# Attention scores, masks and the first feed-forward layer as 32-row tiles of the array, in a window attention, linear attention and expert kernel

## The diff under test

The queries are kept once, unpadded, from one activation a half instead of four. Each score product contracts over the 32 rows of its group alone. Scores are made in even steps for two units at once, of groups g and g+1 and the same four windows, products of the two alternating, each unit in its own bank; odd steps make none. The units' order and the places of their outputs follow. The probabilities get a fourth buffer. The masks are copied to the first rows of every group and their products use 32 rows, and the hidden layer's products use the 32 rows of their group. The hidden layer's output has a buffer of its own instead of the queries'.

```diff
--- before.py
+++ after.py
@@ -103,8 +103,6 @@
     c.add("headmask", HEADS)
     c.add("qscale", GROUPS)
     c.add("vmask", 2)
-    c.add("maskq", 3 * WTOK)
-    c.add("maskk", 3 * HEADS * WTOK)
     early = c.n
     c.add("cost", KEYS)
     c.add("sint", KEYS)
@@ -119,11 +117,14 @@
     late = c.n
     c.add("headsel", BLOCKS * 128)
     c.add("expsel", EXPERTS * 128)
-    return c, early, late
+    turned_once = c.n
+    c.add("maskq", 3 * WTOK)
+    c.add("maskk", 3 * HEADS * WTOK)
+    return c, early, late, turned_once
 
 
 WEIGHTS, W_EARLY, W_KEPT = weight_columns()
-CONSTS, C_EARLY, C_KEPT = const_columns()
+CONSTS, C_EARLY, C_KEPT, C_RAW = const_columns()
 
 
 def plan_banks(fills):
@@ -177,6 +178,17 @@
         steps.append(("out", j))
     steps.append(("store",))
     return steps
+
+
+def unit_of(u):
+
+    return 2 * (u // 2 % 2) + u % 2, u // 4
+
+
+def mask_of(t, j, g, wc):
+
+    low, right = g == GROUPS - 1 and j == 1, wc == WCOLS - 1
+    return {(True, False): 0, (False, True): 1, (True, True): 2}.get((low, right)) if t == 1 else None
 
 
 def window_fills():
@@ -328,17 +340,17 @@
         xw = sb("xw", [128, QTOK])
         rs = sb("rs", [128, 2, HALF])
         xh = sb("xh", [128, 2, 2 * HALF])
-        qs = sb("qs", [128, 2, GROUPS, HALF])
+        qs = sb("qs", [128, 2, HALF])
         ks = sb("ks", [128, 2, HALF])
         kbd = sb("kbd", [128, 2, WCOLS, HEADS, WTOK])
         vbd = sb("vbd", [2 * WTOK, 2, WCOLS * GROUPS * 2, 18])
         mx = sb("mx", [PAIRQ, 2, 2 * HEADS])
-        pr = sb("pr", [PAIRQ, 3, 2 * HEADS * WTOK])
+        pr = sb("pr", [PAIRQ, 4, 2 * HEADS * WTOK])
         pts = sb("pts", [2 * WTOK, 2, 4, PAIRQ])
         rz = sb("rz", [PAIRQ, 32])
         o = sb("o", [PAIRQ, PAIRS, GROUPS * CH])
         ot = sb("ot", [128, 2, HALF])
-        hs = qs[:, 0, :, :]
+        hs = sb("hs", [128, GROUPS, HALF])
 
         xl = sb("xl", [128, QTOK])
         lrs = sb("lrs", [128, 2, HALF])
@@ -367,7 +379,9 @@
         yf = lxh
         yo = sb("yo", [TILE, GROUPS, TILES * CH])
 
-        qbias = sb("qbias", [128, 2, GROUPS])
+        qbias = sb("qbias", [128, 2, 1])
+        masks = sb("masks", [128, 3 * WTOK * (1 + HEADS)])
+        maskq, maskk = masks[:, 0:3 * WTOK], masks[:, 3 * WTOK:]
         bias = sb("bias", [128, 2, 6])
         wsa = sb("wsa", [128, 2, FEAT], BF16)
         wsb = sb("wsb", [96, 2, FEAT], BF16)
@@ -376,7 +390,7 @@
         identb = sb("identb", [TILE, TILE], BF16)
 
         scratch = qf[:, :, :].rearrange("p u n -> p (u n)")
-        raw_w, raw_c = WEIGHTS.n - W_KEPT, CONSTS.n - C_KEPT
+        raw_w, raw_c = WEIGHTS.n - W_KEPT, C_RAW - C_KEPT
 
         def raw(name):
             a, n = WEIGHTS.at[name]
@@ -405,7 +419,7 @@
         e_ready, k_ready, gs_ready, ms_ready, kb_ready = sem("e_ready"), sem("k_ready"), sem("gs_ready"), sem("ms_ready"), sem("kb_ready")
         q_ready, dt_ready, r_ready, qn_ready = sem("q_ready"), sem("dt_ready"), sem("r_ready"), sem("qn_ready")
         yt_ready, xl_updated = sem("yt_ready"), sem("xl_updated")
-        setup_step, bias_placed = sem("setup_step"), sem("bias_placed")
+        setup_step, bias_placed, masks_placed = sem("setup_step"), sem("bias_placed"), sem("masks_placed")
         split_step, split_ready = sem("split_step"), sem("split_ready")
         split_placed = [sem(f"split_placed{g}") for g in range(GROUPS)]
         rsplit_step, rsplit_ready = sem("rsplit_step"), sem("rsplit_ready")
@@ -545,10 +559,13 @@
             sp.dma_start(cst[:, 0:C_EARLY], consts[:, 0:C_EARLY]).then_inc(packs_early, 16)
             sp.dma_start(xin[:, :, :], x_tok[0]).then_inc(x_loaded, 16)
             sp.dma_start(wts[:, 0:W_EARLY], weights[:, 0:W_EARLY]).then_inc(packs_early, 16)
+            at, _ = CONSTS.at["maskq"]
+            for g in range(GROUPS):
+                sp.dma_start(masks[32 * g:32 * g + 32, :], consts[0:32, at:at + 3 * WTOK * (1 + HEADS)]).then_inc(masks_placed, 16)
             sp.dma_start(wts[:, W_EARLY:], weights[:, W_EARLY:W_KEPT]).then_inc(packs_late, 16)
             sp.dma_start(scratch[:, 0:raw_w], weights[:, W_KEPT:]).then_inc(packs_late, 16)
             sp.dma_start(cst[:, C_EARLY:], consts[:, C_EARLY:C_KEPT]).then_inc(packs_late, 16)
-            sp.dma_start(scratch[:, raw_w:raw_w + raw_c], consts[:, C_KEPT:]).then_inc(packs_late, 16)
+            sp.dma_start(scratch[:, raw_w:raw_w + raw_c], consts[:, C_KEPT:C_RAW]).then_inc(packs_late, 16)
 
             sp.wait_ge(setup_dve, 3)
             for part in range(PARTS):
@@ -605,6 +622,7 @@
             last.then_inc(setup_pe, 1)
             pe.wait_ge(setup_dve, 4)
             pe.wait_ge(bias_placed, 16 * PARTS)
+            pe.wait_ge(masks_placed, 16 * GROUPS)
             ident = C("ident")
 
             def window(n, s):
@@ -668,34 +686,40 @@
                         last.then_inc(w_fill(("v", t, j, v)), 1)
                 elif kind == "scores":
                     _, t, j, u = s
-                    if u < UNITS:
-
-                        g = u // 2
+                    if u < UNITS and u % 2 == 0:
+
                         if u == 0:
                             pe.wait_ge(qs_ready, nth(n, 4, 2 * t + j))
                             pe.wait_ge(kbd_ready, nth(n, 4, 2 * t + j))
-                        bank = w_claim(pe, n, ("s", t, j, u))
+                        banks = [w_claim(pe, n, ("s", t, j, u + e)) for e in range(2)]
+                        last = [None, None]
                         for pp in range(2):
                             for m in range(2):
-                                wc = 4 * (u % 2) + 2 * pp + m
-                                dst = bank[64 * m:64 * m + WTOK, pp * HEADS * WTOK:(pp + 1) * HEADS * WTOK]
-                                low, right = g == GROUPS - 1 and j == 1, wc == WCOLS - 1
-                                cut = t == 1 and (low or right)
-                                last = mm(dst, qs[:, j, g, wc * WTOK:(wc + 1) * WTOK], kbd[:, j, wc, :, :], stop=not cut)
-                                if cut:
-
-                                    kindno = {(True, False): 0, (False, True): 1, (True, True): 2}[(low, right)]
-                                    last = mm(dst, C("maskq")[:, kindno * WTOK:(kindno + 1) * WTOK],
-                                              C("maskk")[:, kindno * HEADS * WTOK:(kindno + 1) * HEADS * WTOK],
-                                              start=False)
-                        last.then_inc(w_fill(("s", t, j, u)), 1)
+                                for e in range(2):
+                                    g, half = unit_of(u + e)
+                                    rows = slice(32 * g, 32 * g + 32)
+                                    wc = 4 * half + 2 * pp + m
+                                    dst = banks[e][64 * m:64 * m + WTOK, pp * HEADS * WTOK:(pp + 1) * HEADS * WTOK]
+                                    last[e] = mm(dst, qs[rows, j, wc * WTOK:(wc + 1) * WTOK], kbd[rows, j, wc, :, :],
+                                                 stop=mask_of(t, j, g, wc) is None)
+                                for e in range(2):
+                                    g, half = unit_of(u + e)
+                                    rows = slice(32 * g, 32 * g + 32)
+                                    wc = 4 * half + 2 * pp + m
+                                    kindno = mask_of(t, j, g, wc)
+                                    if kindno is not None:
+                                        dst = banks[e][64 * m:64 * m + WTOK, pp * HEADS * WTOK:(pp + 1) * HEADS * WTOK]
+                                        last[e] = mm(dst, maskq[rows, kindno * WTOK:(kindno + 1) * WTOK],
+                                                     maskk[rows, kindno * HEADS * WTOK:(kindno + 1) * HEADS * WTOK], start=False)
+                        for e in range(2):
+                            last[e].then_inc(w_fill(("s", t, j, u + e)), 1)
                     if 2 <= u < UNITS + 2:
 
                         bank = w_claim(pe, n, ("pt", t, j, u - 2))
                         pe.wait_ge(p_ready, nth(n, 32, 16 * t + 8 * j + u - 2))
                         for k in range(4):
                             last = nc.tensor.transpose(bank[0:2 * WTOK, k * 128:k * 128 + PAIRQ],
-                                                       pr[:, (u - 2) % 3, k * 2 * WTOK:(k + 1) * 2 * WTOK], ident[0:PAIRQ, 0:PAIRQ])
+                                                       pr[:, (u - 2) % 4, k * 2 * WTOK:(k + 1) * 2 * WTOK], ident[0:PAIRQ, 0:PAIRQ])
                         last.then_inc(w_fill(("pt", t, j, u - 2)), 1)
                     if u >= 3:
 
@@ -705,12 +729,12 @@
                         name = ("o", t, j, y // 4)
                         bank = w_claim(pe, n, name) if y % 4 == 0 else wbank[wplace[name][0]]
                         pe.wait_ge(pts_ready, nth(n, 32, 16 * t + 8 * j + y))
-                        g = y // 2
+                        g, half = unit_of(y)
```

(26 more changed lines are left out.)

## What the kernel has to compute

```python
def wmsa(x, wqkv, bqkv, wp, bp, n_heads, mask=None):
    b, nw, n, c = x.shape            # n = 49 tokens of a window, c = 32
    dh = c // n_heads                # 8
    scale = dh ** (-0.5)
    qkv = (x @ wqkv + bqkv).reshape(b, nw, n, 3, n_heads, dh)
    ...
    attn = jnp.einsum('bwhnd,bwhmd->bwhnm', q, k) * scale
    if mask is not None:
        attn = attn + mask[None]
    attn = jax.nn.softmax(attn, axis=-1)
    out = jnp.einsum('bwhnm,bwhmd->bwhnd', attn, v)
    ...
    return out @ wp + bp

def ffn(x, w1, b1, w2, b2):          # 32 -> 128 -> 32 channels
    return jax.nn.gelu(x @ w1 + b1, approximate=False) @ w2 + b2
```

## Where the time went without the edit

| | |
|---|---|
| time before, median of 3 runs | 7761.34 us (7752.24 to 7767.98) |
| span of the profiled execution | 7749.6 us |
| TensorE products busy | 6952.8 us, 90%, 53876 records |
| TensorE weight loads busy | 3829.8 us, 49% |
| VectorE busy | 4854.1 us, 63% |
| ScalarE busy | 3714.7 us, 48% |
| mean granted TensorE clock | 0.976 of full speed |
| mask products (128 rows x 49, moving 196), 960 records | 197.8 us |
| exponential of the probabilities, 1024 of them | 538.8 us, 526 ns each |
| copy of the transposed tile, 1024 of them | 556.7 us, 544 ns each |
| maxima, 1024, and subtractions, 1024 | 575.5 us and 580.1 us |

### Profiler output for the unedited kernel

One profiled execution on the slowest core, in us unless ns is written; L12 is line 12 of the kernel. 1 busy time (PEld: TensorE's weight loads), 2 busy tenths in 40 slices (PEclk: granted clock), 3 DMA queues, 4 the chain that ended last, 5 costly groups with the idle time before them and its releaser, 6 DMA issues.

```text
span 7749.6 us, 147710 instructions
## 1 busy us (share of the span) xinstructions
PE 6952.8 (90%) x53876; PEld 3829.8 (49%) x53876; DVE 4854.1 (63%) x9455; ACT 3714.7 (48%) x6721; POOL 414.4 (5%) x164
## 2 busy tenths in 40 slices
PE   7998899998899998999988998889998899988897
PEld 4445555455454554544555544545455454544552
DVE  4666666656666666666666666666666666666665
ACT  4554444544445544455444454444554445544442
POOL 0000000000000000000000000000000000000000
PEclk9999999999999999999999999999999999999998
DMA  1000000000000000000000000000000000000000
GB/s 44 8 12 12 12 6 8 12 12 12 10 3 12 12 12 12 6 8 12 12 12 6 7 12 12 12 11 2 12 12 12 12 6 8 12 12 12 4 8 11
DMA packets 68401, 82.76 MB, mean 11 GB/s; under 512 B 13504, under 2 KB 66752, under 8 KB 67008
## 3 DMA queue, kind: packets, MB, share of 16 engines
q1 hardware_dynamic: 67520, 71.38, 3.5%
HBM read 19.94 MB, written 12.85 MB: 4 GB/s over the span
## 4 chain that ended last, share of the span: by engine, by line
PE 74%; DVE 13%; issue 6%; ACT 4%; SPq 1%; DMA 1%; DVEq 0%; ACTq 0%
PE lbank L587 40%; PE wbank L587 27%; PE wbank L697 5%; DVE lrs L1177 1%; DVE mx L1135 1%; SPq L563 1%; DMA xsb<-lxparts 1%; DVE qf L1234 1%; ACT qs L935 1%; PE wbank L725 1%; ACT lrs L972 1%; DVE qf L1224 1%; PE wbank L617 1%; ACT rs L928 0%; DVE vbd L1125 0%
## 5 line engine op out<-in xcount | busy, mean ns | idle before, releaser
L945 ACT ACTIVATE pts<-wbank 98x452 f32<-98x452 f32 x1024 | 556.7, 544 | 992.4 <-PE wbank L697 992.1
L587 PE MATMUL wbank<-kbd,qs 128*49 128x196 f32 x8192 | 931.8, 344 | 47.7 <-DVE pr L1137 47.7
L977 ACT ACTIVATE ex<-lbank,cst 112x512 f32<-112x512 f32 x896 | 586.6, 684 | 603.5 <-PE lbank L587 599.7
L1210 DVE SCALAR_TENSOR_TENSOR kf<-ex,lbank 112x512 f32<-112x512 f32 x896 | 592.0, 685 | 414.7 <-ACT ex L977 407.6
L1234 DVE TENSOR_TENSOR qf<-qf,lbank 128x392 f32<-128x392 f32 x1024 | 535.0, 558 | 444.7 <-PE lbank L587 435.6
L1135 DVE TENSOR_REDUCE mx<-wbank 113x8 f32<-113x392 f32 x1024 | 575.5, 562 | 289.4 <-PE wbank L587 262.9
L1026 POOL TENSOR_TENSOR kbd<-ks,cst 128x1568 f32<-128x1568 f32 x128 | 361.7, 2837 | 7053.8 <-DVE ks L1118 7053.8
L587 PEld LDWEIGHTS wbank<-kbd,qs 128*49 128x49 f32 x8192 | 488.1, 125 | 455.5 <-issue 260.4
L942 ACT ACTIVATE pr<-pr 113x392 f32<-113x392 f32 x1024 | 538.8, 526 | 350.4 <-DVE pr L1137 333.6
L984 ACT ACTIVATE ex<-lbank,cst 128x392 f32<-128x392 f32 x1024 | 552.2, 586 | 296.4 <-PE lbank L587 296.4
L1224 DVE SCALAR_TENSOR_TENSOR qf<-ex,lbank 128x392 f32<-128x392 f32 x1024 | 535.2, 559 | 227.3 <-ACT ex L984 227.3
(11 more groups left out here) (157 smaller groups left out, 10030.4 us busy)
## 6 DMA issues: line engine op xcount, KB each, us to landing
xsa<-lxparts SPq DMA_DIRECT2D x512, 49.0 KB, 1.9
xin<-x_dram SPq DMA_DIRECT2D x32, 392.0 KB, 3.9
xsb<-lxparts SPq DMA_DIRECT2D x256, 49.0 KB, 1.9
out_dram<-yo SPq DMA_DIRECT2D x32, 392.0 KB, 3.1
qf<-weights_dram SPq DMA_DIRECT2D x1, 1600.0 KB, 11.8
qf<-consts_dram SPq DMA_DIRECT2D x1, 1536.0 KB, 17.8
cst<-consts_dram SPq DMA_DIRECT2D x1, 1434.0 KB, 14.6
wts<-weights_dram SPq DMA_DIRECT2D x1, 1130.0 KB, 7.5
```

The lines of the kernel that those rows point to most:

```text
L587: return nc.tensor.matmul(dst, lhsT, rhs, start=start, stop=stop)
L945: nc.scalar.activation(pts[:, u % 2, :, :], bank[0:2 * WTOK, :].rearrange("p (k q) -> p k q", k=4)[:, :, 0:PAIRQ], ACT.Copy)\
L977: nc.scalar.activation(ex[0:TILE, s[1] % 3, :], bank[0:TILE, :], ACT.Exp, bias=C("minus1", TILE)).then_inc(e_ready, 1)
L1210: V.scalar_tensor_tensor(out=kf[:, k % 4, :], in0=ex[0:TILE, k % 3, :], scalar=1.0, in1=lbank[lplace[("zk", k)][0]][0:TILE, :], op0=ALU.mi ...
```

## Forecast, written ahead of the run

The prediction took TensorE to bound the kernel where the change acts. Savings on scores, hidden layer, masks and query activations made 700 us gross, 60% or 420 us landing: 7340 us expected, between 7120 and 7600.

## Timing with the edit

Slower: a run takes 2.6% more time than it did.

The changed kernel takes 7954.19 us (7943.27 to 7974.49), the kernel before 7764.66 us in the same comparison: a ratio of 1.0258, 95% interval 1.0237 to 1.0278. It is slower by 2.6%.

The account below looks back on a forecast made before the run.

Parts of the forecast that it names:

- TensorE holds the end: Where the change acts, TensorE was put on the chain of waits for 74% of the span, VectorE 13%, ScalarE 4%.
- Row tiles overlap, as column tiles do: In TensorE's array, products packed by rows were taken to run side by side, as those packed by columns already did.
- Scores at 150 ns a product, 315 us saved: Score products, four at a time: 227 ns each down to 150 ns, 77 ns x 4096 = 315 us saved.
- Hidden layer from 736 to 220 ns a product, 265 us saved: Hidden layer: 512 products of 736 ns become groups of four, at some 220 ns each, 265 us saved.
- Masks lose 70 us: Mask products, 197.8 us in all, were to lose about 70 us.
- Three of four query activations go, 50 us: Query activations: three of four go; they stand with 1% on the chain, so about 50 us saved.
- 60% of 700 us lands, the rest going to activations, pairing and some slow clock together: Whole kernel: of 700 us gross, 420 us lands; remaining activations, scores waiting for the previous softmax and slow clocks take the rest.
- the term for the slow clock: TensorE's clock: more idle time may bring more slow clock, as in a stretch granted 0.51; no size of its own.
- The strongest way to the other side: fp32 row tiles don't overlap, tile-shape changes drain the array, pairing costs VectorE about 0.1 us per unit: 7880 us; slower: 0.07.

## Looking back

### Why the prediction was wrong

The prediction was 7340 us, faster by 5%; the kernel became slower by 2.6%, at 7954 us.

**The main cause.** The chip granted TensorE its full 2.4 GHz for less of the time: the mean granted clock fell from 0.976 to 0.883. Span times clock, the time at full clock, fell by 544 us; what the lower level of 1.2 GHz held back grew by 744 us. The clock falls where TensorE's work gets thinner, and the change thins it in two ways: its products use fewer rows of the array, and it waits more. That fewer rows do it, even where they keep TensorE just as busy, is shown in the kernel before. With nothing but the rows of the score products cut from 128 to 32, in the same order, with the same columns, the clock fell from 0.976 to 0.878 and the time rose from 7758 to 8575 us, by 10.6%. A unit's scores without masks took 0.87 us at full clock with either. Of these 816 us some 238 are, by an estimate, overlap lost at half clock: score products on 32 rows no longer overlapped with the mask products left on 128. That a clock held back lands in the time is seen within the changed kernel: the same stretch of the program took 108.8 us in an image with a clock of 0.95 and 118.0 us in one with 0.87, at equal busy times of VectorE and ScalarE.

Being occupied is not enough. In one stretch without masks, with the same instructions and TensorE busy for 4.36 and then 5.00 of 5.00 us, the kernel before kept its clock at 1.00, and with only its scores cut to 32 rows it had 0.87 and 0.50. And 17 unread products on 128x128 put into a wait of the changed kernel (4.05 us) left the next group at full speed, 0.88 us, in all 32 images, while 17 on 32x32 in the same place (3.67 us) left it at 1.44 to 1.56 us in all 32. The Trainium skill says in "TensorE: Matmul & The Clock Gate", Part 1: The HAM clock gate, that the clock is set by how busy TensorE has recently been. The waits agree with it: behind one of 3.98 us the next group took 1.55 us in place of 0.88. The rows above do not, if busy means occupied.

Point by point:

- *TensorE holds the end.* It did and does: 74% of the chain before, 73% after.
- *Row tiles overlap, as column tiles do.* They do, as long as neighbours have the same number of rows. The scores of two units took 0.88 us where one took 0.87, and a half's hidden layer went from 2.87 to 0.94 us, 3.05 times faster. The Trainium skill, "TensorE: Matmul & The Clock Gate", Part 3: Packing small matmuls, has a speedup of 3.07 measured for four row tiles at 512 moving columns; the trace agrees, at 392.
- *Scores at 150 ns a product, 315 us saved.* 579.5 us over 4096 products is 141 ns, 352 us saved, with part of it at the low clock.
- *Hidden layer from 736 to 220 ns a product, 265 us saved.* 235 ns where the four start together, 338 ns on average (173.0 us over 512), 192 us saved. The 736 ns were a mean that took in the key and query products; without their 200.2 us it is 712 ns (364.7 us over 512).
- *Masks lose 70 us.* 35 us, with part of them at the low clock.
- *Three of four query activations go, 50 us.* ScalarE's busy time for them fell from 304.9 to 75.2 us; what of it reached the end was not measured apart.
- *60% of 700 us lands, the rest going to activations, pairing and some slow clock together.* This is the step that failed, and in it the term for the slow clock. The prediction saw a stretch at a granted clock of 0.51 behind one with TensorE busy for 6.27 of 10 us and gave all three causes 280 us together. The clock alone took 744 us. It was treated as following idle time only, so that cutting the rows of a product looked free; and it falls with them. The stretch was no usual one either: around the gate 29 of 32 images before the change ran at half clock for 3.4 us or less, and 31 of 32 after it for 23.9 us.
- *The strongest way to the other side: no overlap, drains at each change of tile shape, and VectorE's lost lookahead through the pairing, 7880 us.* The time was near, by luck; the mechanism was another. Row tiles overlap, and the pairing pays: without it the changed kernel takes 8348 us, 394 us more. Changing shapes does cost something where products of different rows alternate, and the change avoids that by taking the masks to 32 rows too. With the scores on 32 rows and the masks left on 128, a group of 16 records took 6.61 us at half clock in place of 2.89.

The pairing has a cost of its own all the same. TensorE waits 244.6 us for VectorE's subtractions where it waited 47.7, up to 4.0 us at a time beside the gate steps. With the pairing kept and the score products back on all rows the clock came to 0.901 only, and the kernel took 8389 us; masks and hidden layer stayed on 32 rows there. So there are two routes to the low clock, idle waits and small products, and taking one of them away did not bring the clock back. How the 744 us divide between them was not settled: the two do not add up, since the clock without pairing (0.865) is lower than with it (0.883).

Cutting the rows of the hidden layer alone in the kernel before shows the trade in small: 187 us of product time less, clock 0.954, and 7802 us against 7757, 0.6% slower.

### What to carry to other kernels

Before work on TensorE is made smaller, look at the granted clock beside the busy share, and compare kernels by span times clock as well as by span: here one fell by 7% while the other rose by 2.6%. Cutting the contraction of the scores to fewer rows without making products overlap gave nothing and cost 10% here; with overlap it can still lose where other engines' serial chains leave TensorE thin work. Zero padding that fills the array was not waste here: it held the clock. Products that alternate should be cut to the same number of rows, or they lose the overlap that they had.

### What the runs showed of the hardware that was not expected

- The granted clock depends on how much of the array the products use, not only on how long TensorE is occupied: 0.976 with scores on 128 rows and 0.878 on 32, at 0.87 us for eight score records in both.
- Products on 32 rows and products on 128 rows did not overlap: 8 score and 8 mask records took 6.61 us at half clock with the rows mixed, 2.89 with all on 128, 2.88 with all on 32.
- The levels seen are full and half clock. The same score group of 16 records took 0.88 us at full clock and 1.55 us in a window granted 0.52.
- Added work can pay, if by little: with 4.05 us of unread 128x128 products in a wait of each image the changed kernel took 7927 us in place of 7954; with 32x32 products in their place, 8031 us.
